# Gram matrices stored by sequence, chunk, token tile and head, in four stores per sequence; the inverses' loads and stores in four parts

## The chip, the cores and the metric

The kernel runs on one core of one Trainium2 chip. The metric is the device time of one execution in microseconds (us). Before the change it is 3560.85 us, the median of three runs (3556.83 to 3576.09).

A core has five engines that run their own instruction streams and meet through semaphores: TensorE (PE, with its weight loads as PEld), VectorE (DVE), ScalarE (ACT), GpSimd (POOL) and SyncE (SP). SP only issues DMA transfers here. POOL issues some of its own; its transfers stand in the profile as queue q0, and those of SP as queue q1. Both are worked off by the same 16 DMA engines. `dma_start(to, from)` issues one transfer, and `then_inc(sem, 16)` raises the semaphore by 16 when it has landed.

## The reference, cut to what matters

The input is 32 sequences of 512 tokens and 256 channels. A layer norm is followed by two branches, a feed-forward network with blockwise FP4 rounding and a gated delta-rule attention with 4 heads of 64 channels; the output is their sum with the input. The change touches one part of the attention, the inverse of a small triangular matrix for each chunk of 32 tokens and each head:

```python
inv = -(kb @ jnp.swapaxes(k, -1, -2)) * strict_lower      # 32 x 32 per chunk and head
for i in range(1, chunk):
    inv = inv.at[..., i, :].add(jnp.einsum('...j,...jk->...k', inv[..., i, :], inv))
inv = inv + jnp.eye(chunk, dtype=q.dtype)
u = inv @ v
w = inv @ kb
...
S, outs = jax.lax.scan(step, S0, (mv(q), mv(k), mv(u), mv(w)))
```

There are 32 sequences x 16 chunks x 4 heads = 2048 such matrices, 4 KB each.

## The kernel before

The program is six stages, one after the other, each a block that all engines enter and leave together: `constants`, `ffn` (the feed-forward branch), `project` (queries, keys, values, Gram matrices), `local_convs` (two causal convolutions, and most of the inverses), `scan` (the recurrence over chunks, and the remaining inverses) and `mix` (gates, combination, output). Stages hand their data on in DRAM. The order on every engine is written out by hand: `pipeline` and `unrolled` take a list of (lag, function) pairs and call, in step t, each function for item t - lag in the order of the list. The engines keep to that order strictly.

**project** takes one sequence per step. Tokens are named here by three indices: the token tile j (4 tiles of 128 tokens), the chunk q in the tile (4 chunks of 32 tokens) and the head h (4). PE multiplies the keys of a tile with themselves (line 1049), DVE scales the products and writes them to `gm` (`gram`, line 858, four instructions per sequence), a buffer of 128 partitions x 2 buffers x tile x head x 128. Of each 128 x 128 product only the four 32 x 32 blocks on the diagonal are wanted, and SP stores them (`store_gram`, line 755): for each chunk q and each tile j one transfer of 32 partitions x 4 heads x 32 floats, 16 KB in rows of 128 bytes, 16 transfers per sequence. `gm` has two buffers, so DVE waits before sequence n until the 16 stores of sequence n - 2 have landed (`before(dve, g_out, n, b, 16)`, line 854). In each step SP issues in this order: the input load, the store of the queries, the values (line 736, and eight transfers of line 739), the gates (742), the keys (746 and 748), the 16 Gram stores of one sequence earlier (755) and the moments (760). That is 31 transfers per sequence.

**local_convs** runs two things side by side. SP, PE and ACT do the convolutions. POOL and DVE do 12 of the 16 batches of inverses: a batch is 128 matrices, one per partition, 4 KB each. It holds one token tile j, 8 sequences, 4 chunks and 4 heads. POOL loads a batch with one transfer of 512 KB (`load`, line 1153), DVE inverts it row by row (`invert`, lines 1180 and 1181) and writes the transposed result to the single buffer `XT` (line 1186), and POOL stores it with one transfer (`store`, line 1159). The program for POOL is load(0), load(1), store(0), load(2), store(1), load(3) and so on, since a load goes two batches ahead into one of two buffers. The tile `wgu` lends its space to the loaded matrices and `wd` to `XT`; the profile shows them under these names.

**scan** does the other 4 batches on SP and DVE (loads in line 1316, stores in line 1323), between its own transfers. It then reads all inverses back per sequence (line 1339): 32 partitions x 16 (chunk, head) x 32 floats, in rows of 128 bytes.

Of the kernel before, what the change touches and what calls it, by code (L numbers as in the profile page):

```python
# [11 lines left out]
P = 128  # L12
L, D = 512, 256
H, DV = 4, 64
CH = 32
# [3 lines left out]
TPS = L // P  # L19
# [115 lines left out]
def build(nc, a, out):  # L135
# [3 lines left out]
    with es:  # L139
# [6 lines left out]
        def dram(name, shape):  # L146
# [520 lines left out]
def project(nc, a, d, c, banks, B):  # L667
# [6 lines left out]

    gram_d = d["gram"].rearrange("j s q h i k -> s q j i h k")

    ORDER = (5, 0, 1, 2, 3, 4)
    es = ExitStack()
    with es:
# [44 lines left out]
        def _(sp):  # L724
# [38 lines left out]
            for b in range(2):  # L763
                m = (B - b + 1) // 2
                for s, per in ((q_out, 16), (v_out, 144), (k_out, 32), (b_out, 16), (g_out, 256), (vs_out, 16)):
                    sp.wait_ge(s[b], per * m)
# [31 lines left out]
        def _(dve):  # L798
# [50 lines left out]
            def gram(i):  # L849

                def f(n, b):
                    if i == 0:
                        dve.wait_ge(nb_ready, n + 1)
                        before(dve, g_out, n, b, 16)
                    jj, par = i // 2, i % 2
                    dve.wait_ge(gram_ready, 2 * n + jj + 1)
                    tiles = slice(2 * jj, 2 * jj + 2)
                    v.tensor_tensor(gm[:, b, tiles, par::2, :].rearrange("p j h k -> p h j k"),
                                    banks[:, 3 + par, :].rearrange("p (h j k) -> p h j k", h=2, j=2),
                                    bc(nb[:, tiles, par::2].rearrange("p j h -> p h j"), P, 3),  # L860
                                    ALU.mult).then_inc(gm_taken, 1)
                return f
# [195 lines left out]
def local_convs(nc, a, d, c, psum, B):  # L1058
# [7 lines left out]
    T = G * TPS  # L1066
    gram_d, inv_d = (d[m].rearrange("j s q h i k -> j (s q h) (i k)") for m in ("gram", "inv"))
    es = ExitStack()
    with es:
# [70 lines left out]
        def _(pool):  # L1140
# [4 lines left out]
            def units(n, j):  # L1145
                first = (n - j) * (P // TPS)
                return bass.ds(first if isinstance(n, int) else pool.snap(first), P)
# [12 lines left out]

            pipeline(pool, EARLY, [(0, load), (1, store)], ways=4)
            all_over(pool, inv_out, EARLY)

        @block.vector
        def _(dve):
            v = nc.vector

            def stored(eng, n, b):
                if not isinstance(n, int) or n >= 1:
                    eng.wait_ge(inv_out[1 - b], (n - b) * 8 + 16 * b)  # L1170

            def invert(n, b):
                arrived(dve, gram_in, n, b)
                x = X[:, b, :, :]
# [66 lines left out]
def scan(nc, a, d, c, banks, B):  # L1241
# [11 lines left out]
    with es:  # L1253
# [43 lines left out]
        inv_d = d["inv"].rearrange("j s q h k i -> j s k (q h) i")  # L1297
        units = {m: d[m].rearrange("j s q h i k -> j (s q h) (i k)") for m in ("gram", "inv")}

        def batch(m):  # L1300
            n = EARLY + m
            return n % TPS, slice(n // TPS * P, n // TPS * P + P)

# [5 lines left out]
        def _(sp):  # L1309
            def load_gram(n, j):  # L1310
                if n % 2 == 0 and n // 2 < LATE:
# [3 lines left out]
                    jj, rows = batch(m)  # L1315
                    sp.dma_start(X[:, m % 2, :, :].rearrange("p i k -> p (i k)"), units["gram"][jj, rows, :]).then_inc(gram_in[m % 2], 16)

            def store_inverse(n, j):
                if n % 2 == 1 and n // 2 < LATE:
                    m = n // 2  # L1320
                    sp.wait_ge(inverted, m + 1)
                    jj, rows = batch(m)
                    sp.dma_start(units["inv"][jj, rows, :], XT[:, m % 2, :, :].rearrange("p i k -> p (i k)")).then_inc(inv_stored[m % 2], 16)

            def load(n, j):
                b, first = j % 2, (n - j) * (ST // TPS)
                if n == EARLY:
                    for b_ in range(2):
                        sp.wait_ge(inv_stored[b_], 16 * ((LATE + 1 - b_) // 2))
                for g in range(2):  # L1330
# [84 lines left out]
        def _(dve):  # L1415
# [35 lines left out]
            def invert(half):  # L1451

                def f(n, j):
# [5 lines left out]
                    if part == 0:  # L1459
                        dve.wait_ge(gram_in[m % 2], 16 * (m // 2 + 1))  # L1460
                    for i in (2 * part + 1, 2 * part + 2):
# [8 lines left out]
                    if part == 15:  # L1470
# [3 lines left out]
                        if m >= 2:  # L1474
                            dve.wait_ge(inv_stored[m % 2], 16 * (m // 2))
                        v.tensor_tensor(XT[:, m % 2, :, :], x.rearrange("p i j -> p j i"), c["mask_inv"][:, :, :],
# [625 lines left out]
```

## Time and profile before

| What | Before |
|---|---|
| median of 3 runs | 3560.85 us (3556.83 to 3576.09) |
| the profiled execution | 3560.11 us |
| its span | 3558.6 us |
| PE busy | 3143.5 us (88%) |
| DVE busy | 2890.4 us (81%) |
| ACT busy | 1967.9 us (55%) |
| POOL busy | 1530.6 us (43%) |
| queue q1 (SP) | 756880 packets, 468.89 MB |
| queue q0 (POOL) | 9600 packets, 29.37 MB |

All numbers of the trace come from the one profiled execution, counted from the start of its span. The busy shares are means over six stages with different limits, so a stage has to be looked at by itself: project runs up to about 1961 us, local_convs from there to about 2287 us, scan until about 2900 us, and mix to the end. An instruction marked SPq is the issue of a transfer, and its duration is the time for which SP is held by it, not the time of the transfer. The time from an issue to the landing of its data is given apart.

### The profile page before, as it was taken

To read this page: it belongs to the slowest core of one execution; us is meant where nothing else is said; L and a number is where in the kernel's file an instruction comes from. 1 tells how busy PE (TensorE), PEld (TensorE's weight loads), DVE (VectorE), ACT (ScalarE), POOL (GpSimd) and SP (SyncE) were. 2 spreads that over 40 slices of the span, in tenths; PEclk is the share of its full clock that TensorE was granted. 3 is DMA by queue.
4 is the path that set the end of the run, shared out by engine and by line. 5 is a ranking of instruction groups with operands and counts; after the bars stand their busy time and mean duration, and the time that the engine had idled before them with its cause. 6 is when DMAs were issued, how large, how long until landed. Compare 5 with 4: busy or idle time off the path is not lost. (4 is left out here: it accounts for less than half of the span.)

```text
span 3558.6 us, 70557 instructions
## 1 busy us (share of the span) xinstructions
PE 3143.5 (88%) x20578; PEld 2188.4 (61%) x20578; DVE 2890.4 (81%) x8028; ACT 1967.9 (55%) x4594; POOL 1530.6 (43%) x2112
## 2 busy tenths in 40 slices
PE   2999999999999979999995678398999977999997
PEld 1666666666666635544443567377878864666665
DVE  4888888888888859988885688688876647999996
ACT  2445444454454448888884778222223326777775
POOL 1454544544544556666662000132232314555553
PEclk9999999999999999999997789689999997999988
DMA  2333333221121126766675899867777747666662
GB/s 58 88 80 83 90 80 94 65 59 57 55 59 55 55 73 165 186 170 183 173 180 139 206 304 270 180 144 162 163 164 164 173 106 219 211 217 217 215 211 75
DMA packets 771454, 502.51 MB, mean 141 GB/s; under 512 B 408328, under 2 KB 722848, under 8 KB 768160
## 3 DMA queue, kind: packets, MB, share of 16 engines
q1 hardware_dynamic: 756880, 468.89, 50.2%
q0 software_dynamic: 9600, 29.37, 2.4%
q8 instruction: 114, 1.87, 0.2%
q10 hardware_dynamic: 4752, 1.50, 0.2%
q14 instruction: 108, 0.88, 0.1%
HBM read 293.79 MB, written 222.56 MB: 145 GB/s over the span
## 5 line engine op out<-in xcount | busy, mean ns | idle before, releaser
L641 PE MATMUL banks<-wgu,f_xT 128*128 128x352 f32 x2048 | 643.5, 467 | 27.2 <-ACT f_xT L585 23.6
L641 PEld LDWEIGHTS banks<-wgu,f_xT 128*128 128x128 f32 x2048 | 380.8, 191 | 252.3 <-issue 60.3
L984 PE MATMUL banks<-p_xT,wqkv 128*128 128x512 f32 x768 | 370.7, 610 | 43.2 <-DVE p_y L812 30.4
L659 PE MATMUL banks<-wd,f_hT 128*128 128x256 f32 (+1 forms) x1536 | 377.5, 387 | 2.6 <-ACT f_hT L609 2.6
L659 PEld LDWEIGHTS banks<-wd,f_hT 128*128 128x128 f32 (+1 forms) x1536 | 280.7, 189 | 98.7 <-issue 42.5
L614 ACT COPY f_dn<-banks 128x256 f32<-128x256 f32 x128 | 47.8, 373 | 514.1 <-PE banks L659 514.1
L810 DVE SCALAR_TENSOR_TENSOR p_y<-banks,taps,p_y 128x511 f32<-128x511 f32 x320 | 237.5, 742 | 57.6 <-ACT p_y L895 51.4
L1234 PE MATMUL banks<-l_win,l_band 128*128 128x128 f32 x896 | 201.1, 399 | 91.4 <-DMA l_band<-bands_d 82.7
L984 PEld LDWEIGHTS banks<-p_xT,wqkv 128*128 128x128 f32 x768 | 132.9, 191 | 197.2 <-issue 99.6
L1234 PEld LDWEIGHTS banks<-l_win,l_band 128*128 128x128 f32 x896 | 184.4, 225 | 108.0 <-issue 97.5
L501 POOL TENSOR_TENSOR f_rs<-f_rs,nhalf 128x1 f32<-128x1 f32 x128 | 75.8, 592 | 387.0 <-DVE f_rs L535 387.0
L1394 POOL TENSOR_TENSOR s_solver<-s_ib,s_br 32x512 f32<-32x512 f32 x128 | 139.0, 1086 | 206.0 <-DMA s_br<-br_d 199.2
L511 POOL TENSOR_TENSOR f_hq<-f_hq,f_hs 128x704 f32<-128x704 f32 x128 | 177.8, 1389 | 113.2 <-DVE f_hq L194 113.2
L1522 ACT COPY s_S<-banks 64x512 f32<-64x512 f32 x120 | 69.5, 579 | 267.7 <-PE banks L1626 267.7
L792 POOL TENSOR_TENSOR p_sq<-p_cT 128x512 f32<-128x512 f32 x128 | 133.2, 1041 | 140.8 <-ACT p_cT L910 140.8
L506 POOL TENSOR_TENSOR f_xq<-f_xq,f_xs 128x256 f32<-128x256 f32 x128 | 168.4, 1316 | 56.2 <-DVE f_xq L194 52.0
L779 POOL TENSOR_SCALAR p_part<-p_up,taps 128x511 f32<-128x511 f32 (+2 forms) x96 | 150.9, 1572 | 79.4 <-ACT p_up L899 65.9
L1860 DVE SCALAR_TENSOR_TENSOR m_o<-m_X,m_pr,m_o 128x256 f32<-128x256 f32 x384 | 169.5, 501 | 3.4
L1180 DVE TENSOR_TENSOR wgu<-wgu 128x30 f32<-128x30 f32 (+4 forms) x360 | 119.5, 332 | 63.9 <-DMA wgu<-gram_d 51.9
L2029 PE MATMUL banks<-m_xT,wg 128*128 128x512 f32 x256 | 143.1, 710 | 27.1 <-DMA m_xT<-xnT_d 27.1
L895 ACT ACTIVATE p_y<-banks,taps 128x512 f32<-128x512 f32 x160 | 109.5, 684 | 100.8 <-PE banks L984 98.0
L1601 PE MATMUL banks<-s_r,s_solver 128*128 128x64 f32 x1024 | 139.7, 281 | 28.3 <-DVE s_r L1431 13.8
(247 smaller groups left out, 7846.2 us busy)
## 6 DMA issues: line engine op xcount, KB each, us to landing
loc_d<-l_loc SPq DMA_DIRECT2D x32, 1024.0 KB, 16.5
s_qk<-qkT_d SPq DMA_DIRECT2D x64, 512.0 KB, 6.3
m_X<-loc_d SPq DMA_DIRECT2D x64, 512.0 KB, 6.2
f_x<-in_hidden_states SPq DMA_DIRECT2D x128, 128.0 KB, 2.3
xnT_d<-f_xT SPq DMA_DIRECT2D x128, 128.0 KB, 1.8
f_keep<-in_hidden_states SPq DMA_DIRECT2D x128, 128.0 KB, 2.0
bands_d<-taps_d SPq DMA_DIRECT2D x16, 1024.0 KB, 7.4
acc_d<-f_dn POOLq DMA_DIRECT2D x128, 128.0 KB, 2.0
```

The source lines that it names most:

```text
L506: g.tensor_tensor(q3, q3, bc(xs[:, b, 1, :], QB, 2), ALU.mult).then_inc(xq_ready, 1)
L511: g.tensor_tensor(q3, q3, bc(hs[:, b, 1, :], QB, 2), ALU.mult).then_inc(hq_ready, 1)
L641: ins = t.matmul(psum[2 + 2 * m + half][:, 0:GH], xT[:, b, 2 + k, :], c["wgu"][:, k, at:at + GH], start=k == 0, stop=k == 1)
L659: ins = t.matmul(psum[1][:, 0:D], hT[0:w, b, k, :], c["wd"][0:w, k, :], start=k == 0, stop=k == 5)
L779: pool_chain.link(g.tensor_scalar(part[:, k:], up[:, 0:L - k], w[:, ORDER[0], 3 - k:4 - k], None, ALU.mult))
L810: conv_chain.link(v.scalar_tensor_tensor(yy[:, k:], uu[:, 0:L - k], w[:, i, 3 - k:4 - k], yy[:, k:], ALU.mult, ALU.add))
L984: ins = t.matmul(banks[:, p % 2, :], c["wqkv"][:, k, i // 2, (i % 2) * P:(i % 2 + 1) * P], xT[:, b, k, :], start=k == 0, stop=k == 1)
L1234: ins = nc.tensor.matmul(psum[i % 4][:, at:at + 2 * T].rearrange("p (w t) -> p w t", w=2), lhsT, tiles[:, :, :, chan], start=True, stop=True)
L1394: ins = g_.tensor_tensor(solver[r, b, g, :, c:c + CH].rearrange("p (q h) i -> p q h i", q=NQ), ib[r, b, g, :, :].rearrange("p (q h) i -> p ...
L1601: ins = mm(own[g][m, DV * h:DV * h + DV], solver[m, j % 2, g, H * q + h, :], r_[m, g, DV * h:DV * h + DV], start=h == 0, stop=True, skip_g ...
L1860: ins = v.scalar_tensor_tensor(oj, path(b, k, j), pr[:, b % 2, j, WEIGHT[k]:WEIGHT[k] + 1], oj, ALU.mult, ALU.add)
L2029: mm(psum[2 + m][:, :], c["wg1"][:, k, m * P:(m + 1) * P], xT[:, b, k, :], start=k == 0, stop=False)
```

## The change

`gram_d` in DRAM gets another order of its dimensions: from (tile, sequence, chunk, head) to (sequence, chunk, tile, head), each entry a 32 x 32 matrix. The tile and the head are now next to each other in DRAM, as they are in `gm`, so the two can be one dimension of 16 and one transfer holds the four tiles of a chunk: 4 transfers of 64 KB per sequence, still in rows of 128 bytes. The semaphore counts follow.

A batch of inverses holds the same matrices as before, but the matrices of one tile are no longer contiguous in DRAM. Partitions are now sorted by head first, and the load of a batch is four transfers, one per head, of 32 partitions x 4 KB each. The layout of `inv_d` stays, and since its batches follow the partitions of the loads, each store is four transfers too. This holds on POOL in local_convs and on SP in scan. Nothing else changes on PE, DVE or ACT.

```diff
-            gram=dram("gram_d", [TPS, B, L // P, H, CH, CH]),
+            gram=dram("gram_d", [B, L // P, TPS, H, CH, CH]),
...
-    gram_d = d["gram"].rearrange("j s q h i k -> s q j i h k")
+    gram_d = d["gram"].rearrange("s q j h i k -> s q i (j h) k")
...
                 for q in range(4):
                     rows = slice(CH * q, CH * q + CH)
-                    for j in range(TPS):
-                        sp.dma_start(gram_d[n, q, j], gm[rows, b, j, :, rows]).then_inc(g_out[b], 16)
+                    sp.dma_start(gram_d[n, q], gm[rows, b, :, :, rows].rearrange("p j h k -> p (j h) k")).then_inc(g_out[b], 16)
...
-                        before(dve, g_out, n, b, 16)
+                        before(dve, g_out, n, b, 4)
...
-    gram_d, inv_d = (d[m].rearrange("j s q h i k -> j (s q h) (i k)") for m in ("gram", "inv"))
+    gram_d = d["gram"].rearrange("s q j h i k -> j h (s q) (i k)")
+    inv_d = d["inv"].rearrange("j s q h i k -> j h (s q) (i k)")
+    U = P // H
...
             def load(n, j):
                 b = j % 2
                 past(pool, inverse_ready, n, 2)
                 hold(pool, fence_pool)
-                pool.dma_start(X[:, b, :, :].rearrange("p i k -> p (i k)"), gram_d[j, units(n, j), :]).then_inc(gram_in[b], 16)
+                for h in range(H):
+                    r = slice(U * h, U * h + U)
+                    pool.dma_start(X[r, b, :, :].rearrange("p i k -> p (i k)"), gram_d[j, h, units(n, j), :]).then_inc(gram_in[b], 16)
 
             def store(n, j):
                 b = j % 2
                 pool.wait_ge(inverse_ready, n + 1)
                 hold(pool, fence_pool)
-                pool.dma_start(inv_d[j, units(n, j), :], XT[:, :, :].rearrange("p i k -> p (i k)")).then_inc(inv_out[b], 16)
+                for h in range(H):
+                    r = slice(U * h, U * h + U)
+                    pool.dma_start(inv_d[j, h, units(n, j), :], XT[r, :, :].rearrange("p i k -> p (i k)")).then_inc(inv_out[b], 16)
...
             def invert(n, b):
-                arrived(dve, gram_in, n, b)
+                dve.wait_ge(gram_in[b], (n - b) * 8 * H + 16 * H)
...
                     jj, rows = batch(m)
-                    sp.dma_start(X[:, m % 2, :, :].rearrange("p i k -> p (i k)"), units["gram"][jj, rows, :]).then_inc(gram_in[m % 2], 16)
+                    for h in range(H):
+                        r = slice(U * h, U * h + U)
+                        sp.dma_start(X[r, m % 2, :, :].rearrange("p i k -> p (i k)"), units["gram"][jj, h, rows, :]).then_inc(gram_in[m % 2], 16)
```

The order on SP in project, over one sequence in the steady stretch; each row is a line, the tiles and the shape of a transfer, and how often it stands there in a row. Before:

```order
L736 DMA v_d<-p_vt 128x4x256
L739 DMA v_first_d<-p_vt 64x4x64 x4
L739 DMA v_second_d<-p_vt 64x4x64 x4
L742 DMA br_d<-p_br 128x4x12
L746 DMA k_d<-p_kt 128x4x256
L748 DMA qkT_d<-p_kk 128x2x512
L755 DMA gram_d<-p_gm 32x4x32 x16
L760 DMA moments_d<-p_vs 128x4x25
```

The same place after the change:

```order
L736 DMA v_d<-p_vt 128x4x256
L739 DMA v_first_d<-p_vt 64x4x64 x4
L739 DMA v_second_d<-p_vt 64x4x64 x4
L742 DMA br_d<-p_br 128x4x12
L746 DMA k_d<-p_kt 128x4x256
L748 DMA qkT_d<-p_kk 128x2x512
L754 DMA gram_d<-p_gm 32x16x32 x4
L759 DMA moments_d<-p_vs 128x4x25
```

The place of the Gram stores is the same; 16 issues have become 4, each with four times the rows.

The order on POOL at the start of local_convs (`wgu<-gram_d` loads a batch, `inv_d<-wd` stores one). Before:

```order
L1143 MEMSET l_win 64x16x64 x2
L1153 DMA wgu<-gram_d 128x1024 x2
L1159 DMA inv_d<-wd 128x1024
L1153 DMA wgu<-gram_d 128x1024
L1159 DMA inv_d<-wd 128x1024
```

After:

```order
L1144 MEMSET l_win 64x16x64 x2
L1156 DMA wgu<-gram_d 32x1024 x8
L1164 DMA inv_d<-wd 32x1024 x4
L1156 DMA wgu<-gram_d 32x1024 x4
L1164 DMA inv_d<-wd 32x1024 x4
```

Each load now stands behind four issues of the store before it, and is itself four issues.

The order on SP at the start of scan. Before:

```order
L1316 DMA wgu<-gram_d 128x1024
L1334 DMA s_qk<-qkT_d 128x8x128 x4
L1339 DMA s_ib<-inv_d 32x16x32
L1340 DMA s_br<-br_d 32x4x12
L1341 DMA s_vt<-v_d 32x4x256
```

After:

```order
L1326 DMA wgu<-gram_d 32x1024 x4
L1346 DMA s_qk<-qkT_d 128x8x128 x4
L1351 DMA s_ib<-inv_d 32x16x32
L1352 DMA s_br<-br_d 32x4x12
L1353 DMA s_vt<-v_d 32x4x256
```

The first load of the stage's own data comes behind three more issues.

## Rows read from the trace of the kernel before

**Rows 1.** Busy time by stretch: us, each engine's busy us, clock, DMA share, GB/s

```profile
1400.00:1900.00 500.00, 468.44 (x2442) 245.67 (x2440) 447.23 (x1067) 413.54 (x789) 321.74 (x255) 1.00 0.69 177
1912.00:1961.00 49.00, 11.04 (x68) 9.21 (x68) 10.66 (x45) 5.07 (x19) 0.00 (x0) 0.50 0.47 117
1961.00:2287.00 326.00, 229.48 (x1024) 210.26 (x1024) 264.57 (x744) 229.26 (x384) 14.70 (x26) 0.82 0.89 245
```

**Rows 2.** Timeline of SP, one sequence of project: start us, duration us, line, transfer, count

```profile
1615.07 0.38 SPq L760 DMA_DIRECT2D moments_d<-p_vs  x1
...
1625.77 8.90 SPq L755 DMA_DIRECT2D gram_d<-p_gm  x16
1634.77 0.38 SPq L760 DMA_DIRECT2D moments_d<-p_vs  x1
```

**Rows 3.** Lines 755 and 1339: issue ns min/median/max; the last row is 1339's landing

```profile
L755 SPq DMA_DIRECT2D gram_d<-p_gm x512: 316/432/1229, 1348.3 to 1954.5; - x171
L1339 SPq DMA_DIRECT2D s_ib<-inv_d x128: 431/432/2732, 2292.7 to 2873.3; - x128
DMA to landing us min/median/max: 2.2/2.8/6.2
```

**Rows 4.** Timeline of DVE and PE in project; in brackets the idle time before

```profile
1344.97 0.68 DVE L858 TENSOR_TENSOR p_gm<-banks,p_nb 128x512 f32<-128x512 f32 x1
...
1497.85 1.29 DVE L858 TENSOR_TENSOR p_gm<-banks,p_nb 128x512 f32<-128x512 f32 x2 [0.98 <-DMA gram_d<-p_gm]
...
1892.77 1.29 DVE L858 TENSOR_TENSOR p_gm<-banks,p_nb 128x512 f32<-128x512 f32 x2 [1.50 <-DMA gram_d<-p_gm]
...
1911.58 1.29 DVE L858 TENSOR_TENSOR p_gm<-banks,p_nb 128x512 f32<-128x512 f32 x2 [4.95 <-DMA gram_d<-p_gm]
...
1921.27 2.08 PE L1049 MATMUL banks<-p_kk 64*128 64x128 f32 x16 [0.68 <-ACT p_kk L951]
...
1930.22 1.29 DVE L858 TENSOR_TENSOR p_gm<-banks,p_nb 128x512 f32<-128x512 f32 x2 [9.55 <-DMA gram_d<-p_gm]
...
1934.89 2.11 DVE L872 BATCH_NORM_STATS2 p_vs<-p_vt 128x6 f32<-128x64 f32 x16
```

**Rows 5.** Timeline of ACT and SP, end of project and start of local_convs

```profile
1916.08 0.59 ACT L941 COPY p_vt<-banks 128x512 f32<-128x512 f32 x1 [6.59 <-PE banks L1021]
...
1929.57 0.51 SPq L736 DMA_DIRECT2D v_d<-p_vt  x1
...
1937.45 8.95 SPq L755 DMA_DIRECT2D gram_d<-p_gm  x16
...
1947.24 7.66 SPq L755 DMA_DIRECT2D gram_d<-p_gm  x16
1955.00 0.38 SPq L760 DMA_DIRECT2D moments_d<-p_vs  x1
1961.13 0.51 SPq L1109 DMA_DIRECT2D l_win<-v_first_d  x1
```

**Rows 6.** Waits of DVE: us in total, times, longest us

```profile
DVE p_gm L858 <- DMA gram_d<-p_gm: 38.7, 23, 9.5
DVE wgu L1180 <- DMA wgu<-gram_d: 51.9, 3, 45.0
```

**Rows 7.** Line 1153, POOL's loads: issue ns min/median/max, then landing of all 12

```profile
L1153 POOL DMA_DIRECT2D wgu<-gram_d x12: 530/530/612, 1962.8 to 2232.6; - x12
DMA to landing us min/median/max: 4.8/19.2/26.2
```

**Rows 8.** Timeline of DVE in local_convs, two waits for a loaded batch

```profile
1981.99 0.20 DVE L1180 TENSOR_TENSOR wgu<-wgu 128x30 f32<-128x30 f32 x1 [44.98 <-DMA wgu<-gram_d]
...
2058.06 0.20 DVE L1180 TENSOR_TENSOR wgu<-wgu 128x30 f32<-128x30 f32 x1 [3.61 <-DMA wgu<-gram_d]
```

**Rows 9.** POOL's DMA queue from 1962 to 1990 us: packets, MB, share of 16 engines

```profile
q0 software_dynamic: 288, 1.05, 16.3%
```

**Rows 10.** Timeline of POOL, the last store of local_convs

```profile
2280.03 0.54 POOL L1159 DMA_DIRECT2D inv_d<-wd  x1 [23.41 <-DVE wd L1186]
```

More of the change, by code:

```diff
@@ L764, in _ @@
                 m = (B - b + 1) // 2
-                for s, per in ((q_out, 16), (v_out, 144), (k_out, 32), (b_out, 16), (g_out, 256), (vs_out, 16)):
+                for s, per in ((q_out, 16), (v_out, 144), (k_out, 32), (b_out, 16), (g_out, 64), (vs_out, 16)):
                     sp.wait_ge(s[b], per * m)
@@ L1145, in units @@
             def units(n, j):
-                first = (n - j) * (P // TPS)
-                return bass.ds(first if isinstance(n, int) else pool.snap(first), P)
+                first = (n - j) * (P // TPS // H)
+                return bass.ds(first if isinstance(n, int) else pool.snap(first), U)
             def load(n, j):
@@ L1158, in store @@
                 hold(pool, fence_pool)
-                pool.dma_start(inv_d[j, units(n, j), :], XT[:, :, :].rearrange("p i k -> p (i k)")).then_inc(inv_out[b], 16)
+                for h in range(H):
+                    r = slice(U * h, U * h + U)
+                    pool.dma_start(inv_d[j, h, units(n, j), :], XT[r, :, :].rearrange("p i k -> p (i k)")).then_inc(inv_out[b], 16)
             pipeline(pool, EARLY, [(0, load), (1, store)], ways=4)
-            all_over(pool, inv_out, EARLY)
+            for b in range(2):
+                pool.wait_ge(inv_out[b], 16 * H * ((EARLY - b + 1) // 2))
         @block.vector
@@ L1169, in stored @@
                 if not isinstance(n, int) or n >= 1:
-                    eng.wait_ge(inv_out[1 - b], (n - b) * 8 + 16 * b)
+                    eng.wait_ge(inv_out[1 - b], (n - b) * 8 * H + 16 * H * b)
             def invert(n, b):
-                arrived(dve, gram_in, n, b)
+                dve.wait_ge(gram_in[b], (n - b) * 8 * H + 16 * H)
                 x = X[:, b, :, :]
@@ L1297, in scan @@
         inv_d = d["inv"].rearrange("j s q h k i -> j s k (q h) i")
-        units = {m: d[m].rearrange("j s q h i k -> j (s q h) (i k)") for m in ("gram", "inv")}
+        units = {"gram": d["gram"].rearrange("s q j h i k -> j h (s q) (i k)"),
+                 "inv": d["inv"].rearrange("j s q h i k -> j h (s q) (i k)")}
+        U = P // H
         def batch(m):
             n = EARLY + m
-            return n % TPS, slice(n // TPS * P, n // TPS * P + P)
+            return n % TPS, slice(n // TPS * U, n // TPS * U + U)
         def ready(eng, s, n):
@@ L1322, in store_inverse @@
                     jj, rows = batch(m)
-                    sp.dma_start(units["inv"][jj, rows, :], XT[:, m % 2, :, :].rearrange("p i k -> p (i k)")).then_inc(inv_stored[m % 2], 16)
+                    for h in range(H):
+                        r = slice(U * h, U * h + U)
+                        sp.dma_start(units["inv"][jj, h, rows, :], XT[r, m % 2, :, :].rearrange("p i k -> p (i k)")).then_inc(inv_stored[m % 2], 16)
             def load(n, j):
@@ L1328, in load @@
                     for b_ in range(2):
-                        sp.wait_ge(inv_stored[b_], 16 * ((LATE + 1 - b_) // 2))
+                        sp.wait_ge(inv_stored[b_], 16 * H * ((LATE + 1 - b_) // 2))
                 for g in range(2):
@@ L1459, in f @@
                     if part == 0:
-                        dve.wait_ge(gram_in[m % 2], 16 * (m // 2 + 1))
+                        dve.wait_ge(gram_in[m % 2], 16 * H * (m // 2 + 1))
                     for i in (2 * part + 1, 2 * part + 2):
@@ L1474, in f @@
                         if m >= 2:
-                            dve.wait_ge(inv_stored[m % 2], 16 * (m // 2))
+                            dve.wait_ge(inv_stored[m % 2], 16 * H * (m // 2))
                         v.tensor_tensor(XT[:, m % 2, :, :], x.rearrange("p i j -> p j i"), c["mask_inv"][:, :, :],
```

## The prediction

> **What bounds the kernel now.** The page shows PE busiest, but its shares are means over six stages, so I cut the span into stretches first. The reader is to see that in project DVE is busy 447 of 500 us and PE 468 [rows 1]: no engine is full, and something else sets the pace. The timeline of SP shows what. SP issues back to back: the moments of one sequence at 1615.07 and of the next at 1634.77, 19.70 us apart, and the rows between follow each other with gaps of about 0.05 us [rows 2]. The 16 Gram stores are 8.90 us of it, 45%. The waits show the other end: DVE stood 38.7 us, 23 times, before it could overwrite `gm`, because old Gram stores had not landed [rows 6]. The timeline of DVE shows when. The second sequence's Gram step starts at 1344.97 with no wait, the tenth at 1497.85 after the first wait of 0.98 us, the thirtieth at 1892.77 after 1.50 us, the last two after 4.95 and 9.55 us [rows 4]. So SP falls behind from the start, the two buffers hide it for nine sequences, and from then on SP is the pace. After the last compute of the stage SP still works off its queue until 1955.4, and the next stage begins at 1961.13 [rows 5].
>
> In local_convs the pace is the chain of inverses. DVE waits 44.98 us for its first batch, inverts 12 batches and waits 51.9 us in all, three times [rows 6, 8]; the last inverse is stored at 2280.03 [rows 10], near the stage's end.
>
> **Project, compute's own pace.** Without the wait the tenth step would start at 1496.87, eight steps after 1344.97: 18.99 us each. Twenty steps on, the thirtieth comes at 1876.7 instead of 1892.77: -16.1 us. The two sequences behind it fill an emptying pipeline. The 31st no longer waits: -4.95 us. The 32nd starts at 1930.22, but its products were there at 1921.27 + 2.08 = 1923.35 [rows 4]: -6.9 us. DVE's last work of the stage now ends at 1934.89 + 2.11 = 1937.0, and would end at 1937.0 - 27.9 = 1909.1.
>
> **Project, SP's own pace.** No row shows a Gram store of 512 rows. The nearest is the load of the inverses in scan, the same shape (32 x 16 x 32): its issue has a median of 432 ns, the same as the store of 128 rows [rows 3]. In the 8.90 us some 1.3 us are a backlog of the transfers ahead (16 x 0.47 with gaps is 7.6 us). Four stores then take 4 x 0.47 + 1.3 = 3.2 us, and SP needs 19.70 - 5.7 = 14.0 us per sequence against 18.99 of compute. The bounds: 1.9 us with the backlog gone, 7.6 us if the issue went by rows; I take 3.2, the row of the same shape. At the end SP issues from 1929.57 to 1955.38, 25.8 us, of which 8.95 and 7.66 are Gram stores [rows 5]. With 3.2 and 1.9 instead it takes 14.3 us. Its start, the copied values of the last sequence, is free of the last wait but not of the -16.1 and -4.95: the copy that ends at 1916.67 [rows 5] comes at 1895.6, so it ends near 1910, as does DVE. The stage's last issue moves from 1955.4 to about 1910.5: **-44.6 us** (-36 if compute keeps some of its stalls, -47 if SP finishes with DVE). A Gram store has two sequences' time to land; landing 2.8 us [rows 3] instead of less hides there.
>
> **local_convs, the first batch.** Here the change adds. A load was one transfer, issued in 0.53 us, landing after 4.8 us at best, 19.2 in the median and 26.2 at worst [rows 7]; the difference is the traffic of SP's queue. From 1962 to 1990 us POOL's queue shows 288 packets with 1.05 MB for two loads [rows 9]: 256 of 4 KB, and 32 that carry nothing to speak of, 16 to a load, one for each DMA engine at the end of a transfer. So an engine has 8 + 1 = 9 packets of a load, and with four parts 8 + 4 = 12. I read the delay as turns that each packet waits for: (19.2 - 4.8) / 9 = 1.6 us each, so three more are **+4.8 us** on the first landing, which DVE waits for in full. Bounds: 0 (closing packets cost no turn and later parts only fill a queue that is busy anyway) and 14.4 (each part pays the idle 4.8 us of a whole load).
>
> **local_convs, the later batches.** A load stands in the queue behind the store issued just before it. Batch 3 landed after 26.2 us and DVE waited 3.61 us [rows 7, 8], so the budget from issue to need is 22.6 us. Store and load together are 18 packets per engine, (26.2 - 4.8) / 18 = 1.19 us each, and six more are +7.1 us. Two of the 11 later loads are over the budget now (the remaining waits are 51.9 - 45.0 = 6.9 us) and would pay that in full, 14 us. Those near the median of 19.2 come to 19.2 + 4.8 + 1.6 (three more issues) = 25.6 and begin to wait, 3 us each for perhaps three. Against that, a batch that waited comes later and meets other traffic, and a late store ahead is paid only once. I take **+14 us**, between 3.2 (two loads later by the issues alone) and 25. The last store has three more issues before the stage can end: 3 x 0.53 = **+1.6 us**.
>
> The Trainium skill bears on this. Its page "DMA: Bandwidth & Descriptors", section "Queues, rings and completion order", says that each DMA engine goes round its queues packet by packet; by that rule a closing packet would also wait for one large packet of the other queue, which is the reading above, though no row here shows a turn by itself. The same page's section on the anatomy of a GpSimd transfer gives each one a fixed cost of about 2 us beside its bytes. If four parts paid it one after another, a load would be 6 us later, and that is the second rival below, priced there from rows.
>
> **scan.** Three more issues of 0.43 us stand ahead of the stage's first loads: **+1.3 us**, or nothing if the bytes already in flight hide them. The other three loads and four stores stand between SP transfers that are fetched two steps ahead; the two steps are the cover, and without it they would cost 7 x 1.4 = 10 us. mix is untouched.
>
> **Sum.** -44.6 + 4.8 + 14 + 1.6 + 1.3 = -22.9 us. The profiled execution took 3560.1 us, 1.5 more than its span and 0.7 less than the median of the runs. 3560.1 - 22.9 = 3537 us.
>
> **Rivals.**
> - *The parts cost only their issue.* The loads overlap in the queue, and closing packets wait for nothing: 1.6 + 3.2 + 1.6 + 0, so -44.6 + 6.4 = -38, 3522 us. For it: closing packets are empty. Against: a load that takes 4.8 us alone takes 26.2 in traffic [rows 7], with only 16% of the engines' time going to its queue [rows 9], so it is turns, not bytes, that it lacks.
> - *Each part pays a fixed time after the other.* The shortest landing of a 64 KB transfer is 2.2 us [rows 3]. Three more are 6.6 us on each load: 6.6 on the first, 19.2 + 6.6 - 22.6 = 3.2 on each of 11 others (35 us), 6.6 on the last store: 48 + 1.3 - 44.6 = +5, 3565 us. Against: the parts are issued together and nothing makes one wait for the other.
> - *The inverse chain becomes the loss* (the slower side). Store and load share POOL's queue, 24 packets per engine instead of 18. The decision is at (44.6 - 4.8 - 1.6 - 1.3) / 11 = 3.4 us of new wait for every batch. If the parts pay 4.8 us each in turn, a load lands at 19.2 + 14.4 = 33.6, 11 us over the budget, 121 us in all: 3560 + 121 + 14 - 44.6 = 3651 us.
> - *SP's issue goes by rows.* Four stores of 2 us each leave SP at the old pace, and the added parts cost 22 us: 3582 us. Against: the 432 ns of two shapes with 128 and 512 rows [rows 3].
>
> **How the numbers follow.** The forecast 0.50, its own range 3527 to 3549. Parts cheap 0.24. Each part fixed 0.15 (3550 to 3570). Inverse chain 0.06. Issue by rows 0.05. A range of 3517 to 3557 leaves out under 2 in 10: below it a first rival better than priced, above it most of the last three. This measurement can tell about 0.5% from no change, 18 us: faster means below 3543. Faster gets 0.24 and most of the forecast, 0.71; within 0.5% gets the forecast's slow edge and most of the second rival, 0.18; slower 0.11.
>
> **What would show it.** Right: DVE's wait for `gram_d` from `p_gm` is gone; steps of project 19.0 us apart; SP idle in each; local_convs begins near 1916; its DVE waits grow from 51.9 to about 70 us; POOL's queue has 12 x 2 x 48 = 1152 more packets. Wrong: the issue of a Gram store well above 0.5 us; project's pace still above 19.4 us, which would mean another bound close behind; landings of the four parts equal to those of one transfer, or over 30 us.

## The result, and the profile after

The changed kernel takes 3539.18 us (median of 10 runs, 3531.04 to 3557.14) against 3557.31 us before (10 runs, 3541.95 to 3576.09). The ratio is 0.9945, with a 95% interval of 0.9926 to 0.9965: 0.55% faster, between 0.35% and 0.74%. The forecast was 3537 us in a range of 3517 to 3557. The changed kernel was timed twice more, beside other groups of runs of the kernel before: 0.9924 (0.9894 to 0.9955) and 0.9917 (0.9895 to 0.9939).

The profiled execution is another matter. It took 3557.14 us, the slowest of its ten runs, with a span of 3555.6 us, only 3.0 us under the span before. The reader has to cut both spans at the stage borders, where SP issues the first transfer of the next stage. Differences of these times:

| Stage | Before, us | After, us | Difference |
|---|---|---|---|
| up to the first load of project | 1274.7 | 1274.9 | +0.2 |
| project | 686.4 | 642.5 | -43.9 |
| local_convs | 326.4 | 344.3 | +17.9 |
| scan | 643.3 | 671.2 | +27.9 |
| mix | 627.8 | 622.7 | -5.1 |

The second and the third of these changes belong to the edit. That of scan does not, as e11 and e6 show below. Mix runs the same instructions in every version and took 622.7 to 635.2 us over the kept profiles, so 5 us there tell nothing.

**Project.** Busy time by stretch of the changed kernel (start:end, us, then busy us of PE, PEld, DVE, ACT and POOL with instruction counts, granted clock, DMA share, GB/s):

```profile
1400.00:1868.00 468.00, 454.70 (x2370) 237.81 (x2370) 435.37 (x1027) 401.20 (x765) 309.92 (x246) 1.00 0.70 185
...
1917.00:2261.00 344.00, 227.88 (x1024) 211.84 (x1024) 264.34 (x744) 229.10 (x384) 48.65 (x98) 0.80 0.86 232
```

PE is now busy 97% of the steady stretch; in [rows 1] it was 94%. The timeline of SP in that stretch answers to [rows 2]:

```profile
1613.51 3.65 SPq L754 DMA_DIRECT2D gram_d<-p_gm  x4
1617.25 0.46 SPq L759 DMA_DIRECT2D moments_d<-p_vs  x1
1622.28 0.38 SPq L728 DMA_DIRECT2D p_xT<-xnT_d  x1
...
1632.57 3.71 SPq L754 DMA_DIRECT2D gram_d<-p_gm  x4
1636.37 0.44 SPq L759 DMA_DIRECT2D moments_d<-p_vs  x1
```

The Gram stores hold SP for 3.7 us, not 8.9, and SP now stands idle from 1617.71 to 1622.28 in every sequence: it waits for compute, where compute used to wait for it. It works 19.1 - 4.6 = 14.5 us per sequence. The end of project answers to [rows 4, 5], first DVE and then SP:

```profile
1876.94 1.28 DVE L857 TENSOR_TENSOR p_gm<-banks,p_nb 128x512 f32<-128x512 f32 x2
...
1892.02 1.29 DVE L857 TENSOR_TENSOR p_gm<-banks,p_nb 128x512 f32<-128x512 f32 x2 [0.70 <-PE banks L1048]
...
1900.44 1.29 DVE L857 TENSOR_TENSOR p_gm<-banks,p_nb 128x512 f32<-128x512 f32 x2 [1.16 <-PE banks L1048]
...
1909.23 2.19 SPq L754 DMA_DIRECT2D gram_d<-p_gm  x4
1911.52 0.45 SPq L759 DMA_DIRECT2D moments_d<-p_vs  x1
1917.40 0.51 SPq L1110 DMA_DIRECT2D l_win<-v_first_d  x1
```

The thirtieth Gram step starts at 1876.94 (1892.77 before). No bracket names `gram_d` any more, only PE. The last issue ends at 1911.97 instead of 1955.38, and local_convs begins at 1917.40 instead of 1961.13.

**local_convs.** The timeline of DVE, its waits for a loaded batch (three before, [rows 6, 8]):

```profile
1941.83 0.20 DVE L1186 TENSOR_TENSOR wgu<-wgu 128x30 f32<-128x30 f32 x1 [34.70 <-DMA wgu<-gram_d]
...
2015.63 0.20 DVE L1186 TENSOR_TENSOR wgu<-wgu 128x30 f32<-128x30 f32 x1 [1.19 <-DMA wgu<-gram_d]
...
2115.32 0.20 DVE L1186 TENSOR_TENSOR wgu<-wgu 128x30 f32<-128x30 f32 x1 [2.86 <-DMA wgu<-gram_d]
...
2150.27 0.20 DVE L1186 TENSOR_TENSOR wgu<-wgu 128x30 f32<-128x30 f32 x1 [10.56 <-DMA wgu<-gram_d]
```

The first bracket is shorter than before only because DVE came out of project closer to the border: its last work there ended at 1907.13, 10.3 us ahead of it, and 24.1 us ahead of it before. From POOL's first issue to DVE's start it is 22.7 us now (1919.1 to 1941.83) and 19.2 us before (1962.8 to 1981.99). The line of POOL's loads with their landing answers to [rows 7]:

```profile
L1156 POOL DMA_DIRECT2D wgu<-gram_d x48: 489/489/559, 1919.1 to 2203.6; - x48
DMA to landing us min/median/max: 3.1/11.6/32.7
```

The DMA view of 1918 to 1948 us, POOL's queue (packets, MB, share of the 16 engines), answers to [rows 9]:

```profile
q0 software_dynamic: 384, 1.05, 15.3%
```

Two loads are 384 packets instead of 288, 12 per DMA engine and load, with the same bytes.

The times of the single packets in the trace tell where the first batch loses its time. The first data packet of POOL's queue starts 6.8 us after POOL's first issue before the change and 7.3 us after it now. All four parts of the load had been issued by 2.0 us, so it is not their issues that delay the batch. From there the first 128 data packets start within 10.3 us before and within 13.0 us now. The same stretch is 9.9 to 10.4 us in the other runs with whole loads (e3, e9, e6) and 13.1 to 13.5 us in those with loads in parts (e1, e11, e2, e5). A closing packet carries 4 bytes and lasts 9 to 15 ns itself (medians); three more of them per DMA engine go with about 3 us beside SP's transfers. The third load, issued with little traffic beside it, lands 5.1 us after its first issue, against 4.8 us before and 5.2 us in e3: there the parts cost next to nothing.

The end of the stage held a surprise. The timeline of POOL there:

```profile
2247.36 1.93 POOL L1164 DMA_DIRECT2D inv_d<-wd  x4 [21.98 <-DVE wd L1192]
2261.67 1.81 POOL L1382 MEMSET s_S<- 128x2048 f32 x1 [12.38 <-POOLq L421]
```

The last part lands at 2251.5 and scan begins at 2261.7, 10.1 us later. Before, the last store was issued at 2280.03 [rows 10], landed at 2282.9, and scan began 4.6 us after that. Between the two stands an instruction that POOL executes on leaving the block, DRAIN. It takes 2018 ns before and 7898 ns after; e5 and e6 take it apart.

So the 17.9 us of local_convs are: first batch +3.6, later waits +7.7 (14.6 against 6.9), last store +1.3, the block's end +5.6. That is 18.1 before rounding, less 0.2 in the inversions themselves.

### The profile page after: what moved, and what is told of

It is laid out like the page before. It is cut to its first block and busy times, and to the rows that moved or that the text cites. A ratio compares the mean times of both kernels' runs of the same rounds, so it can differ in the third digit from the quotient of the medians.

```text
span 3555.6 us, 70371 instructions
## 1 busy us (share of the span) xinstructions
PE 3157.7 (89%) x20578; PEld 2204.3 (62%) x20578; DVE 2893.9 (81%) x8028; ACT 1968.5 (55%) x4594; POOL 1562.7 (44%) x2184
## 5 line engine op out<-in xcount | busy, mean ns | idle before, releaser
L983 PE MATMUL banks<-p_xT,wqkv 128*128 128x512 f32 x768 | 371.1, 610 | 34.5 <-DVE p_y L811 21.1
L1541 ACT COPY s_u<-banks 128x256 f32<-128x256 f32 x128 | 47.6, 372 | 231.4 <-PE banks L1613 231.4
L1613 PE MATMUL banks<-s_r,s_solver 128*128 128x64 f32 x1024 | 146.8, 290 | 28.1 <-POOL s_solver L1406 13.8
L1186 DVE TENSOR_TENSOR wgu<-wgu 128x30 f32<-128x30 f32 (+4 forms) x360 | 119.4, 332 | 61.3 <-DMA wgu<-gram_d 49.3
```

What stands on the lines that cost most here:

```text
L983: ins = t.matmul(banks[:, p % 2, :], c["wqkv"][:, k, i // 2, (i % 2) * P:(i % 2 + 1) * P], xT[:, b, k, :], start=k == 0, stop=k == 1)
L1613: ins = mm(own[g][m, DV * h:DV * h + DV], solver[m, j % 2, g, H * q + h, :], r_[m, g, DV * h:DV * h + DV], start=h == 0, stop=True, skip_g ...
```

## The experiments

Every timed kernel is compared with runs of the kernel before on the same chip. Theory A: project is paced by the number of SP's issues, and the parts cost time in local_convs. Theory B: the parts cost next to nothing, and what the time lacks was lost in scan.

### e1 and e11: the changed kernel again

> The changed kernel once more, for its stages. Theory A (parts cost in local_convs, clock costs in scan): project again 44 us shorter than before (ends near 1917), local_convs again 10 to 18 us longer, while the scan stage, 28 us longer in the first profile (671 against 643 us), is not tied to the change: its length follows the share of time at the low TensorE clock, and with a granted clock like before's (0.943) it is back within 10 us of 643. Theory B (the scan pays for the change too): scan is again 25 us or more longer, whatever the clock. Time about 3539 us by both.

Measured: 3534.68 us, ratio 0.9924 (0.9894 to 0.9955). Project is 642.5, local_convs 344.3, scan 665.8 us. The first two repeat to 0.1 us. Scan was long again, with the profiled run again the slowest, so this run does not rule theory B out, and e11 takes the changed kernel a third time.

> The changed kernel a third time. Local_convs 344 us again, by the same first landing, waits and drain of 7.9 us. Scan between 631 and 671 us; if it is again over 660 while e9 is near 640, the parts on SP in scan or the later start do reach it, and its time is 20 us or more above e9; if the scan's length follows the time at low clock alone, the medians of e11 and e9 differ by the 16 us of local_convs.

Measured: 3531.53 us, 0.9917 (0.9895 to 0.9939); local_convs 344.5 us, scan 641.2 us. The scan stage in four profiles: the changed kernel first, then e11, the kernel before, and e3:

```profile
2261.70:2932.90 671.20, 598.47 (x9216) 521.54 (x9216) 460.23 (x1273) 174.60 (x512) 185.49 (x196) 0.88 0.66 150
```

```profile
2260.90:2902.10 641.20, 576.84 (x9216) 503.17 (x9216) 459.51 (x1273) 174.63 (x512) 185.94 (x196) 0.92 0.70 157
```

```profile
2287.50:2930.80 643.30, 571.99 (x9216) 498.72 (x9216) 459.29 (x1273) 174.86 (x512) 185.49 (x196) 0.92 0.69 156
```

```profile
2244.90:2876.10 631.20, 567.99 (x9216) 496.27 (x9216) 458.66 (x1273) 174.81 (x512) 187.74 (x196) 0.93 0.70 159
```

The same instructions take PE 598 us at a mean granted clock of 0.88 and 568 to 577 us at 0.92 or 0.93, while DVE, ACT and POOL hardly change. The same kernel gives 671.2 and 641.2 us. With its four-part transfers on SP it gives 641.2 us against 643.3 before, so the edit costs nothing that shows in scan. One more run says so from the other side: e6 (below) has in scan exactly the instructions of the kernel before, and its profile, again the slowest of its runs, has a long scan too (e1's is 665.8 us, at 0.90 with PE busy 588.9 us):

```profile
2289.10:2953.40 664.30, 590.50 (x9216) 514.57 (x9216) 459.98 (x1273) 174.60 (x512) 182.26 (x195) 0.90 0.67 151
```

So of the 27.9 us of the first profile 26.5 are PE's own longer busy time at the lower clock of that execution. Why the clock was lower there is open.

### e2: only the parts, on the kernel before

```diff
-                pool.dma_start(X[:, b, :, :].rearrange("p i k -> p (i k)"), gram_d[j, units(n, j), :]).then_inc(gram_in[b], 16)
+                for h in range(H):
+                    r = slice(U * h, U * h + U)
+                    pool.dma_start(X[r, b, :, :].rearrange("p i k -> p (i k)"), gram_d[j, units(n, j, h), :]).then_inc(gram_in[b], 16)
```

and the same for the store; the 16 Gram stores and the old layout stay.

> The kernel before, with its 16 Gram stores and old layout, and only the loads and stores of the 12 batches on POOL in four parts of 32 partitions. Theory A: project unchanged (ends near 1961), the first batch 4 us later, local_convs 10 to 18 us longer, time 3557 + 14 = 3571 us. Rival (parts cost only their issue): local_convs 3 to 5 us longer, 3561 us.

Measured: 3576.25 us, ratio 1.0041 (1.002 to 1.0063), 17 us over the 3559.44 of before. Local_convs is 344.2 us, as in the changed kernel, though the layout is the old one and each part reads contiguous memory. The cost belongs to the parts, not to the layout. The waits here are 48.6 us for the first batch and 14.1 us later. By the steps used above the first batch costs +3.8, from 19.2 to 23.0 us after POOL's first issue. The rival (3 to 5 us) falls.

### e3 and e9: the four Gram stores with whole batches

The DRAM side of a transfer may be split where the SBUF side is not. The load names (sequence, chunk) and head as two dimensions against one of 128 partitions, and the partitions are then in the old order, so that the store is one contiguous transfer again:

```diff
-    gram_d = d["gram"].rearrange("s q j h i k -> j h (s q) (i k)")
-    inv_d = d["inv"].rearrange("j s q h i k -> j h (s q) (i k)")
+    gram_d = d["gram"].rearrange("s q j h i k -> j (s q) h (i k)")
+    inv_d = d["inv"].rearrange("j s q h i k -> j (s q h) (i k)")
...
-                for h in range(H):
-                    r = slice(U * h, U * h + U)
-                    pool.dma_start(X[r, b, :, :].rearrange("p i k -> p (i k)"), gram_d[j, h, units(n, j), :]).then_inc(gram_in[b], 16)
+                pool.dma_start(X[:, b, :, :].rearrange("p i k -> p (i k)"), gram_d[j, units(n, j), :, :]).then_inc(gram_in[b], 16)
```

POOL's stores, and SP's loads and stores in scan, are whole transfers again in the same way.

> The changed kernel with its four Gram stores and new gram layout, but each batch loaded by one transfer of 128 partitions (the DRAM side has rows by sequence and chunk, then head) and stored by one transfer as before. Theory A: project as after (ends near 1917), local_convs back to about 322 to 326 us, DVE's waits for batches back to about 52 us in all, time 12 us under after: 3527 us. Rival (the parts cost nothing, scan or noise took the rest): the same as after, 3539 us.

Measured: 3515.29 us, ratio 0.9876 (0.9844 to 0.9909). Project 642.1, local_convs 327.9 us. The waits of DVE for a batch (sum us, count, longest):

```profile
DVE wgu L1185 <- DMA wgu<-gram_d: 39.8, 3, 31.8
```

The line of the loads with their landing:

```profile
L1158 POOL DMA_DIRECT2D wgu<-gram_d x12: 530/530/612, 1918.7 to 2190.3; - x12
DMA to landing us min/median/max: 5.2/19.1/26.5
```

The landing is that of [rows 7] to half a microsecond, and the waits beside the first are 7.9 us (6.9 before). Theory A holds on both sides: the gain of project stays, the loss of local_convs goes. Local_convs is 2 us over the expected 322 to 326, and 1.5 over before.

> e3 once more (four Gram stores, whole batches), beside e10 to e12 on one chip: stages project 642, local_convs 328 us, POOL's drain 2.0 us; 3515 us. If e3's lead over the changed kernel was the state of the clock and not the 16 us of local_convs, its lead over e11 falls under 8 us.

Measured: 3521.35 us, 0.9892 (0.9867 to 0.9918); project 641.9, local_convs 327.3 us. It is 10.2 us ahead of e11 on the same chip, above the 8 us set as the limit, and e3 was 19.4 us ahead of e1; the stages say 16 to 17. This version beats the kernel before and the changed kernel.

### e4 and e12: sixteen and eight Gram stores in the new layout

```diff
-                    sp.dma_start(gram_d[n, q], gm[rows, b, :, :, rows].rearrange("p j h k -> p (j h) k")).then_inc(g_out[b], 16)
+                    for j in range(0, TPS, 2):      # e12: two tiles each; e4 takes one, with step and slices of 1
+                        sp.dma_start(gram_d[n, q][:, H * j:H * (j + 2), :], gm[rows, b, j:j + 2, :, rows].rearrange("p j h k -> p (j h) k")).then_inc(g_out[b], 16)
```

> The changed kernel with its new gram layout, but the Gram stores again one per chunk and tile: 16 of 16 KB. Theory A (the number of issues on SP paces project): steps of 19.7 us again once the buffers are used up, DVE waits about 39 us for the stores, project ends near 1961, time about 3539 + 44 = 3583 us. Rival (the gain comes from the layout, such as rows that land faster): project as after, 3539 us.

The semaphore counts follow.

Measured: 3579.29 us, 1.0045 (1.0022 to 1.0069). The wait of DVE for the Gram stores is back:

```profile
DVE p_gm L858 <- DMA gram_d<-p_gm: 35.5, 23, 9.6
```

The stores of one sequence in SP's timeline are those of before:

```profile
1625.82 8.94 SPq L755 DMA_DIRECT2D gram_d<-p_gm  x16
```

Project is 683.6 us, as in the runs with the old layout (682.2 to 686.4 us), so the layout gives nothing by itself; the count of issues does. What is left is the cost of the parts: local_convs is 344.8 us.

> The changed kernel with eight Gram stores per sequence (two tiles each, 32 KB). By theory A SP then needs 14.0 + 4 x 0.47 = 15.9 us per sequence, under compute's 19.0, so project is as in the changed kernel to 3 us (642 to 645) and no wait for gram stores: the gain is a threshold, not in proportion to the issues. Rival (gain in proportion): project near 657 us.

Measured: 3536.43 us, 0.9944 (0.9919 to 0.9968). Project is 647.4 us, and there is no wait for `gram_d` in it: with eight stores SP is already under compute's pace. The timeline of SP:

```profile
1651.70 5.26 SPq L755 DMA_DIRECT2D gram_d<-p_gm  x8
...
1670.62 5.26 SPq L755 DMA_DIRECT2D gram_d<-p_gm  x8
...
1912.40 3.96 SPq L755 DMA_DIRECT2D gram_d<-p_gm  x8
1916.47 0.40 SPq L760 DMA_DIRECT2D moments_d<-p_vs  x1
```

The steps come 18.92 us apart. The expected 642 to 645 us were missed by 2.4: behind the last compute, SP still works off its queue, and there every issue counts (last issue at 1916.9 instead of 1912.0). So the gain is a threshold in the steady stretch and goes by the count at the stage's end.

### e5 and e6: parts in the loads alone, and in the stores alone

Each is one half of e2's edit.

> The kernel before with only the loads of the 12 batches on POOL in four parts; each store one transfer. By the reading of the closing packets, the first batch lands 3 to 4 us later than in before (three more packets per engine), the later waits are some 3 us more than before's 6.9. POOL's drain at the end of local_convs is 2.0 us as before if it is the four last stores that it waits for, 7.9 us if it goes by all of the stage's parts. Sum local_convs +7 us, 3565 us.

> The kernel before with only the stores of the 12 batches in four parts; each load one transfer. The first batch lands as in before; later loads stand behind three more closing packets per engine and three more issues, so waits some 5 us more; POOL's drain at the stage's end 7.9 us instead of 2.0 if it goes by the last four transfers. Sum local_convs +11 us, 3569 us. The two halves e5 and e6 together should give the 17.8 us that both give at once; if they do not, the parts act on each other (load behind store).

Measured: e5 3571.66 us, 1.0024 (0.9993 to 1.0054), local_convs 338.1 us (+11.7); e6 3572.93 us, 1.0032 (1.0008 to 1.0057), local_convs 330.9 us (+4.5). The expected sizes were the wrong way round, +7 and +11. The sum, 16.2, is near the 17.8 of both. The loads cost most: from the first issue to DVE's start 22.6 us in e5 and 19.2 in e6, and later waits of 12.4 against 4.6 us. In e6 the later waits for a batch were expected to grow by 5 us and fell by 2.3; instead DVE waited 2.2 us once for a store to leave `XT`. The ratios alone would not have told the two apart (e5's interval reaches 1, and e6's median is 13 us above before where its local_convs gives 4.5); the stages do.

DRAIN of POOL at the end of local_convs (duration ns min/median/max, start), for the changed kernel, e5 and e3:

```profile
L1070 POOLq DRAIN  x1: 7898/7898/7898, 2251.8 to 2251.8; - x1
```

```profile
L1070 POOLq DRAIN  x1: 4958/4958/4958, 2289.9 to 2289.9; - x1
```

```profile
L1070 POOLq DRAIN  x1: 2018/2018/2018, 2240.6 to 2240.6; - x1
```

e6 has 4958 too, before has 2018, e2 has 7898. It isn't the last four transfers that it goes by, since e5 ends with one whole store and e6 with four parts, and both have the same. It goes with the number that POOL issued in the stage: 24 in before and e3, 60 in e5 and e6, 96 in the others. (4958 - 2018) / 36 and (7898 - 4958) / 36 are both 81.7 ns. The number of closing packets grows with it, so the two are not told apart. And the number alone does not give the time elsewhere. In `ffn`, where POOL issued 128 transfers, and in `project`, where it issued none, the trace of before has:

```profile
L435 POOLq DRAIN  x1: 1375/1375/1375, 1270.1 to 1270.1; - x1
```

```profile
L679 POOLq DRAIN  x1: 1143/1143/1143, 1900.1 to 1900.1; - x1
```

No run tests what makes the difference.

### e7: the load ahead of the store

```diff
-            pipeline(pool, EARLY, [(0, load), (1, store)], ways=4)
+            pipeline(pool, EARLY, [(0, load), (2, store)], ways=4)
```

on e3.

> e3 (whole transfers) with POOL issuing the load two batches ahead before the store of the finished batch, not behind it. If a load is late because it stands behind the store in POOL's queue, the later waits (7.9 us in e3) fall to 0 to 2 us and local_convs is 6 to 8 us shorter, 3509 us. If it is SP's traffic alone, the waits stay at about 7 us, and the store, now behind, is late before the next XT: 3515 us.

Measured: local_convs 327.2 us, as in e3 (327.9). The waits of DVE in the stage:

```profile
DVE wgu L1185 <- DMA wgu<-gram_d: 31.3, 1, 31.3
DVE wd L1191 <- DMA inv_d<-wd: 8.8, 3, 4.2
```

The loads are on time, all eleven, so they were late because of the store ahead of them in POOL's queue. But the store is late now, and the single `XT` cannot be overwritten: 8.8 us of new wait for 7.9 us of old. The expected gain of 6 to 8 us is not there. The time is 3533.28 us, 0.9935 (0.991 to 0.996), above e3's 0.9876 on another chip's runs and above e8's 0.9888 on the same chip. The profiled run is the fastest of the twelve, and the stages of it (span 3511.3 us) don't show where that would come from, and it stays open.

### e8: SP waits for the first batch

```diff
             sp.wait_ge(c["bands_built"], 16 * PIECES)
+            sp.wait_ge(gram_in[0], 16)
```

on e3.

> e3 with SP holding its first window loads of local_convs until the first batch of POOL has landed. If the first batch is late only because its packets take turns with SP's, it lands after some 5 us instead of 20, the chain of inverses starts 14 us earlier and local_convs is up to 14 us shorter, unless the convolutions, started 5 us later, become the stage's end (their last store landed 5 to 16 us ahead of the chain so far): 3501 to 3512 us. If the delay is POOL's own start, nothing changes: 3515 us or 5 more.

Measured: 3518.23 us, 0.9888 (0.9848 to 0.9929), level with e3. The first batch is there 4.2 us after its issue (1918.6 to 1922.85), not 19.7: it is late only because of SP's transfers beside it. The chain starts 15.5 us earlier, yet scan begins only 3 us earlier (2241.9 against 2244.9). The timeline of DVE:

```profile
1922.85 0.20 DVE L1186 TENSOR_TENSOR wgu<-wgu 128x30 f32<-128x30 f32 x1 [16.64 <-DMA wgu<-gram_d]
...
2151.25 0.20 DVE L1186 TENSOR_TENSOR wgu<-wgu 128x30 f32<-128x30 f32 x1 [9.00 <-DMA wgu<-gram_d]
```

A later load took 31.7 us and cost 9.0 us, and the last store needed 12.9 us to land where it needed 2.9, because SP's last convolution stores now run beside it (landed at 2236.4, a microsecond before it). So 10.0 us of the chain's lead go at the last store and 2.8 us in longer waits between.

### e10: TensorE kept busy before scan

```diff
             unrolled(ROUNDS, [(0, convolve)])
+            for i in range(24):
+                nc.tensor.matmul(psum[6 + i % 2][:, :], c["ident"][:, :], loc[:, 0, 0, 0:8, :].rearrange("p t c -> p (t c)"), start=True, stop=True)
```

on e3.

> e3 with 24 matmuls of 128x512 added on PE after its last convolution, into banks that nobody reads, so that PE isn't idle for all of the last 48 us before scan. In e3 the granted clock is at its lower level from 33 us before scan's first issue to 36 us after it. If PE's idle time causes that, scan starts at the full clock and is 10 to 15 us shorter, 3503 us; if not, scan is as in e9, 3515 us.

Measured: 3517.12 us, 0.9877 (0.9852 to 0.9902), beside e9's 3521.35. PE's idle time before scan fell from 49.2 to 28.7 us. Scan is 643.9 us at a mean clock of 0.92, against 642.4 at 0.92 in e9. The busy time by stretch shows what the clock did, here from 2212 to 2231 us and then from scan's first issue to 2279 us, first e9, then e10:

```profile
2212.00:2231.00 19.00, 0.00 (x0) 0.00 (x0) 17.32 (x50) 0.00 (x0) 0.54 (x1) 0.50 1.01 226
...
2243.70:2279.00 35.30, 7.45 (x76) 5.97 (x80) 15.36 (x9) 0.37 (x1) 20.48 (x17) 0.50 1.16 224
```

```profile
2212.00:2231.00 19.00, 17.48 (x41) 7.42 (x39) 17.32 (x50) 0.00 (x0) 0.54 (x1) 1.00 1.01 226
...
2243.60:2279.00 35.40, 7.43 (x76) 5.96 (x80) 15.47 (x9) 0.37 (x1) 20.46 (x17) 0.50 1.15 223
```

With PE busy the clock stayed at its upper level (1.00, 2.4 GHz) for these 19 us. In scan's first 35 us, with PE busy for 7.4 us, it was at the lower level (0.50, 1.2 GHz) in both. The added work ended 28.7 us before scan's first matmul and bought nothing. A version without any gap wasn't tried.

## Why the prediction was right

The time and the two sides of the sum came out. Part of the closeness is luck. The forecast took 22.9 us off a profiled 3560.1 us; the medians of ten runs differ by 18.1 us, and the median of before was 3557.3 us, so the two misses cancel in part. Project and local_convs alone give -26.0 us. By its steps:

- **Compute's own pace of 18.99 us.** Right. The thirtieth step stands at 1876.94; 1876.7 was computed from the nine sequences before the first wait. That stretch is the measurement of "the kernel without this wait", taken from the profile of before.
- **SP's pace.** Right in kind, a little low: 14.5 us per sequence, not 14.0, since the four stores are 3.7 us and not 3.2. The issue of line 754 has a median of 838 ns, and "well above 0.5 us" was one of the prediction's signs of being wrong. By their place in the group the four take 988, 1308, 753 and 500 ns. The sixteen of before take 986, 1212 and 458 ns and then 432 each, so the first two are held up in both kernels, whatever their rows. The last four of the stage take 498 to 538 ns each. So one such store costs about 0.5 us (0.47 with its gap was assumed), and the backlog is about 1.6 us instead of 1.3. The half microsecond costs nothing below the threshold, and e12 and e4 show between what that lies: 5.3 us of Gram stores are free, 8.9 are not.
- **Project's end.** -43.9 against -44.6. The prediction's own numbers don't quite meet here: its working gives 1895.6 + 14.3 = 1909.9 for the last issue, its text 1910.5, and -44.6 stands for 1910.8. The last issue ended at 1912.0. The last run of issues began at 1896.8, 1.2 us late, and took 15.2 us instead of 14.3, since its two groups of Gram stores took 3.7 and 2.2 us instead of 3.2 and 1.9.
- **First batch.** +3.6 against +4.8. The mechanism stands: 12 packets per engine for 9 (384 for 288), e5 shows the delay with the loads alone, and e8 shows that a whole load without SP's transfers lands after 4.2 us. The packets' times put the delay where the prediction had it, among the packets and not among the issues, at about 1.0 us for each closing packet instead of 1.6. The price was too high because (19.2 - 4.8) / 9 also counted the time before the first packet as turns: that packet starts 6.8 us after the issue here and 1.3 us after it in e8, and (19.2 - 4.8 - 5.5) / 9 is 1.0 us. The Trainium skill's page "DMA: Bandwidth & Descriptors", section "Queues, rings and completion order", has the DMA engines go round the queues packet by packet. The trace fits that, in that 9 packets per engine need 19.2 us beside SP's and 4.2 us alone, but no run shows a single turn.
- **Later batches.** +7.7 against +14, the term that was mis-sized. The estimate made every load later by up to 7.1 us and let two of them pay in full. But from its first issue to its last landing the fourth load took 22.3 us (26.2 before) and the eighth 23.1 (25.7 before), and their waits of 3.6 and 3.3 us became 1.2 and 2.9. The ninth took 34.5 us where it had taken 12.0, and alone paid 10.6. That this is because each load now meets SP's bursts at another time is argued, not shown. The bounds (3.2 to 25) held the sum.
- **Last store.** +1.3 against +1.6.
- **The block's end.** Missing from the sum: +5.6, from the drain. It is part of why the two misses cancel: local_convs was forecast at 20.4 and is 17.9.
- **scan.** Forecast between 0 and +1.3. The third run (e11) against before gives -2.1, below what a profile of this stage can tell, with the clock moving it by 30 us. The three more issues do not show.

Two more of the prediction's signs went against it. DVE's waits for batches did not grow from 51.9 to about 70 us but fell to 49.3 (34.7 and 14.6), since the sign left out that SP's shorter tail in project takes 13.8 us off the first wait. And landings over 30 us were named as a sign of being wrong; one part of the ninth load took 32.7 us. Neither touches the sum, but as signs they were badly chosen.

Of the rivals, "the parts cost only their issue" (6.4 us) falls by e2's 17.8; "each part pays a fixed time" falls by the changed kernel's 17.9 and e2's 17.8 us where it had 48, and by the third load, whose four parts land in 5.1 us; SP's issue by rows falls by 3.7 us where it had 8. The "slower" rival did not come near its limit of 3.4 us of wait in each batch: 7.7 us over eleven. Where the chances leaned on the time's noise they were fair: the ratio 0.9945 lies near the bound of 0.5% and its interval crosses it.

## What to carry to other kernels

Count the issues of the queue, not only its bytes: where a timeline shows a sequencer issuing without a gap, its sum is the pace, and a stretch before the buffers are used up shows the pace without it. Merging issues pays until the next engine's pace and once more behind the last compute; splitting transfers elsewhere to make the merge possible has a price of its own, here 40% of the gain, so look first whether the DRAM side of a whole transfer can take the strange order, as in e3. And where TensorE's clock moves one stage by 30 us between executions, compare stages at like clock, not spans.

## What the runs showed of the hardware that was not expected

- POOL's DRAIN at the end of a stage grew with the number of transfers POOL had issued in it: 2018, 4958 and 7898 ns for 24, 60 and 96, so 81.7 ns each, though all had landed. That holds for local_convs only: at the end of the feed-forward stage it took 1375 ns after 128 transfers.
- A transfer of 512 KB from POOL is not slower for gathering its rows from places 64 KB apart in groups of four (e3): it landed in 5.2 / 19.1 / 26.5 us against 4.8 / 19.2 / 26.2.
- The issue of a store of 512 rows of 128 bytes held SP for 498 to 538 ns with little queued ahead of it (128 rows: 432 ns), and for medians of 988 and 1308 ns in the first two places of a group, right behind other issues (128 rows: 986 and 1212 ns).
- Three more packets of 4 bytes per DMA engine went with 3 us on a load beside SP's transfers, and with 0.3 us or less where there was little beside it (5.1 us against 4.8 and 5.2).
- Added matmuls kept the granted clock at 1.00 from 2212 to 2231 us, where it is 0.50 without them, and scan did not become shorter (643.9 against 642.4 us, e10 and e9): from its first issue to 2279 us the clock was 0.50 in both.
